# A graph network on one core: drains instead of matmul increments in both edge loops

## What was changed

In both edge loops no matmul or transpose carries a semaphore increment any more. Behind each group a TensorE drain, an instruction that waits until the engine's earlier work has ended, carries it. Waits, matmuls, their order and all other engines' work are as before; the dense layer between the loops is not touched.

```diff
--- before.py
+++ after.py
@@ -2165,7 +2165,7 @@
                     for piece in range(3):
                         ins = mm(ps[:, 0, k * D:(k + 1) * D], L0E["ohT"][:, s % 2, k * PART:(k + 1) * PART],
                                  L0E["win"][:, s, k // 2, piece * D:(piece + 1) * D], start=piece == 0, stop=piece == 2)
-                ins.then_inc(S("l0_pre"), 1)
+                pe.drain().then_inc(S("l0_pre"), 1)
 
             def pairs0(m, s):
                 pe.wait_ge(S("l0_joined"), m + 1)
@@ -2177,13 +2177,14 @@
                 for j in range(SLOT // 2):
                     ins = nc.tensor.transpose(ps[:, 1, j * PART:(j + 1) * PART],
                                               L0E["joined"][:, s % 2, j * PART:(j + 1) * PART], ident[:, :])
-                ins.then_inc(S("l0_preT"), 1)
+                pe.drain().then_inc(S("l0_preT"), 1)
 
             def msg0(m, s):
                 pe.wait_ge(S("l0_relu"), m + 1)
                 if not isinstance(m, int) or m >= 1:
                     pe.wait_ge(S("l0_scan"), m)
-                mm(ps[:, 2, 0:PAIRS_E], w_msg[:, :], L0E["pre"][:, s % 2, :], start=True, stop=True).then_inc(S("l0_msg"), 1)
+                mm(ps[:, 2, 0:PAIRS_E], w_msg[:, :], L0E["pre"][:, s % 2, :], start=True, stop=True)
+                pe.drain().then_inc(S("l0_msg"), 1)
 
             def turn0(m, s, related):
                 pe.wait_ge(S("l0_scan"), m + 1)
@@ -2194,7 +2195,7 @@
                 for j in range(SLOT // 2):
                     ins = nc.tensor.transpose(ps[:, 1, PAIRS_E + j * PART:PAIRS_E + (j + 1) * PART],
                                               L0E["scan"][:, s % 2, j * PART:(j + 1) * PART], ident[:, :])
-                ins.then_inc(S("l0_turn"), 1)
+                pe.drain().then_inc(S("l0_turn"), 1)
 
             def build0(n, s, pair):
 
@@ -2205,7 +2206,7 @@
                     at = (g % 2) * GROUP_COLS
                     ins = mm(ps[:, 4 + g // 2, at:at + HOT], ADJ["oh_low"][:, s % 2, g, :], ADJ["oh_hot"][:, s % 2, g, :],
                              start=True, stop=True)
-                ins.then_inc(S("l0_built"), 1)
+                pe.drain().then_inc(S("l0_built"), 1)
 
             def slot0(b, s):
                 n = b * DEPTH + s
@@ -2434,7 +2435,7 @@
                     pe.wait_ge(S("l2_joined"), n - 1)
                 for k in range(SLOT):
                     ins = mm(ps[:, s % 2, k * HID:(k + 1) * HID], L2E["ea"][:, s, k, :], w_e[:, :], start=True, stop=True)
-                ins.then_inc(S("l2_pre"), 1)
+                pe.drain().then_inc(S("l2_pre"), 1)
 
             def sum2(m, s, i):
                 pe.wait_ge(S("l2_relu"), m + 1)
@@ -2490,7 +2491,7 @@
                         pe.wait_ge(S("l2_added"), (m - 1) * 2)
                     for k in range(SLOT):
                         ins = mm(ps[:, 4 + s % 2, 0:HID], L2E["oh"][:, s, k, :], L2E["act"][:, s, k, :], start=k == 0, stop=k == SLOT - 1)
-                    ins.then_inc(S("l2_sum"), 1)
+                    pe.drain().then_inc(S("l2_sum"), 1)
 
                 for n in range(2 * SLOTS):
                     pre2(n, n % SLOTS, n // SLOTS, 1)
@@ -2514,7 +2515,7 @@
                             ins = mm(ps[:, 2 + k, o * 3 * D:(o + 1) * 3 * D], strip[:, o, h, :],
                                      NODE["pieces"][:, bass.ds(group * SRC_G + h, 1), :].rearrange("p o w -> p (o w)"),
                                      start=h == 0, stop=h == SRC_G - 1)
-                    ins.then_inc(S("l3_unit"), 1)
+                    pe.drain().then_inc(S("l3_unit"), 1)
 
                 def unit(g, i, j, part, first):
                     if j < UNITS:
@@ -2534,19 +2535,20 @@
                             nc.tensor.transpose(turned(PART, 6, k), NODE["m"][:, k, :], ident[:, :])
                         for k in range(2):
                             ins = nc.tensor.transpose(turned(D + 1, 6, 2 + k), NODE["hi"][:, k, :], ident[:, :])
-                        ins.then_inc(S("l2_mT"), 1)
+                        pe.drain().then_inc(S("l2_mT"), 1)
                     if j == 3:
                         pe.wait_ge(S("l2_mT_out"), p + 2)
                         pe.wait_ge(S("l2_x"), p + 1)
                         pe.wait_ge(S("l2_gT"), p + 1)
                         mm(ps[:, 7, 0:2 * PART], w_fold[:, :], NODE["mT"], start=True, stop=False)
-                        mm(ps[:, 7, 0:2 * PART], w3_h[:, :], NODE["hT"], start=False, stop=True).then_inc(S("l2_g"), 1)
+                        mm(ps[:, 7, 0:2 * PART], w3_h[:, :], NODE["hT"], start=False, stop=True)
+                        pe.drain().then_inc(S("l2_g"), 1)
                     if j == 5:
                         pe.wait_ge(S("l2_gT"), p + 2)
                         for k in range(2):
                             ins = mm(ps[:, 7, 2 * PART + k * D:2 * PART + (k + 1) * D], NODE["gT"][:, k * PART:(k + 1) * PART], w4[:, :],
                                      start=True, stop=True)
-                        ins.then_inc(S("l2_out"), 1)
+                        pe.drain().then_inc(S("l2_out"), 1)
                 cycles(pe, slot, node, unit)
 
                 def last_unit(t, k, count):
```

## What the kernel has to compute

```python
edge_index = jnp.stack([src, dst])
h = jnp.maximum(_layernorm(x, axis=-1), 0.0)
x = x + _L0_gnn_ref(h, edge_index, W1, b1, W2, b2)       # edge MLP on [x_i, x_j - x_i], segment_max over dst
h = jnp.maximum(_layernorm(x, axis=-1), 0.0)
x = x + _L1_gnn_ref(h, edge_index, W1_l, b1, W1_r, W2_l, b2, W2_r)   # two mean convolutions
h = jnp.maximum(_layernorm(x, axis=-1), 0.0)
x = x + _L2_gnn_ref(h, edge_index, edge_attr_32, W1, b1, W2, b2, W3, b3, W4, b4)
                                  # relu([x[row], edge_attr] @ W1 + b1) @ W2 + b2, scatter mean, node MLP
h = jnp.maximum(_layernorm(x, axis=-1), 0.0)
x = x + _L3_gnn_ref(h, src, dst, 12500)                  # segment_sum of h[src]
```

## The kernel as it stood

| | |
|---|---|
| time, median of 3 runs | 10000.79 us (10000.32 to 10006.38) |
| the profiled execution: span | 12939.9 us |
| busy over that span | PE 8498.5 us, PEld 7266.8, DVE 6149.8, ACT 2633.0, POOL 6080.9 |
| first loop, 1000 to 2000 us of the span | PE 493.38 us, DVE 594.60, ACT 340.03, POOL 540.85 (574 instructions), granted clock 0.66 |
| second loop, 9200 to 11000 us | PE 1386.94 us, DVE 796.76, ACT 211.44, POOL 1022.89 (1079 instructions), granted clock 0.69 |

### Profiler output for the unedited kernel

One profiled execution on the slowest core, in us unless ns is written; L12 is line 12 of the kernel. 1 busy time (PEld: TensorE's weight loads), 2 busy tenths in 40 slices (PEclk: granted clock), 3 DMA queues, 4 the chain that ended last, 5 costly groups with the idle time before them and its releaser, 6 DMA issues.

```text
span 12939.9 us, 217125 instructions
## 1 busy us (share of the span) xinstructions
PE 8498.5 (66%) x63586; PEld 7266.8 (56%) x63586; DVE 6149.8 (48%) x13020; ACT 2633.0 (20%) x6078; POOL 6080.9 (47%) x6411
## 2 busy tenths in 40 slices
PE   3454454444444445439999976677777777777778
PEld 3333333333333333328999975566666666666667
DVE  6555555556555665552012223444444444444445
ACT  2333333333333333320000001111111111111110
POOL 3555555555555555550000035555555555555553
PEclk8666666666666666669999975677767666766667
DMA  3444444444444444448999952333333333333346
GB/s 95 141 140 139 136 135 138 140 139 125 140 139 137 136 136 140 140 139 319 360 347 378 378 201 52 86 107 111 111 109 111 110 109 111 110 110 110 110 112 194
DMA packets 1111610, 1998.90 MB, mean 154 GB/s; under 512 B 424418, under 2 KB 833696, under 8 KB 1062577
## 3 DMA queue, kind: packets, MB, share of 16 engines
q1 hardware_dynamic: 879006, 1667.53, 38.3%
q0 software_dynamic: 205584, 317.44, 10.7%
q10 hardware_dynamic: 26626, 9.63, 0.3%
HBM read 1557.17 MB, written 436.69 MB: 154 GB/s over the span
## 4 chain that ended last, share of the span: by engine, by line
PE 36%; another core or an unknown queue 23%; issue 21%; DVE 13%; DVEq 3%; ACT 1%; DMA 1%; ACTq 0%; POOL 0%; SPq 0%; POOLq 0%
PE ps L2328 12%; PE ps L2492 4%; PE ps L2514 4%; PE ps L2206 4%; PE ps L2436 4%; DVE oh_hot L1432 3%; DVE oh L1311 2%; PE ps L2166 2%; PE ps L2178 2%; PE ps L2186 2%; DVE big L1427 1%; DVE l_part L1921 1%; PE ps L2195 1%; DVE big L1889 1%
## 5 line engine op out<-in xcount | busy, mean ns | idle before, releaser
L758 POOL DMA_INDIRECT rows<-q_table,idx x3125 | 2953.9, 945 | 2562.0 <-ACT idx L910 1596.0
L835 POOL DMA_INDIRECT rows<-r_table,idx x3128 | 2966.0, 948 | 2227.8 <-ACT idx L866 1312.6
L926 ACT CAST xh<-ps 128x784 f32 (+1 forms) x1568 | 1301.1, 830 | 3095.5 <-remote 1963.1
L2492 PE MATMUL ps<-act,oh 128*128 128x128 f32 x6256 | 1409.0, 385 | 733.6 <-issue 345.9
L1728 DVE TENSOR_TENSOR act<-ps,rows 128x512 f32<-128x512 f32 x782 | 539.1, 689 | 2759.8 <-remote 2241.8
L2492 PEld LDWEIGHTS ps<-act,oh 128*128 128x128 f32 x6256 | 1175.5, 276 | 918.7 <-issue 496.5
L2195 PE MATMUL ps<-ident,big 128*128 128x128 f32 x1564 | 471.1, 401 | 1856.4 <-issue 1855.0
L2328 PE MATMUL ps<-big,ring 128*128 128x192 bf16 x18144 | 1581.9, 246 | 12.8 <-DMA ring<-adjacency 12.3
L2328 PEld LDWEIGHTS ps<-big,ring 128*128 128x128 bf16 x18144 | 1549.5, 98 | 22.9 <-DMA ring<-adjacency 13.0
L2436 PE MATMUL ps<-w_e,ea 32*128 32x128 f32 x6256 | 1314.8, 356 | 269.2 <-issue 260.2
L2514 PE MATMUL ps<-big 128*128 (+1 forms) x8764 | 1260.6, 310 | 298.4 <-issue 275.9
(11 more groups left out here) (276 smaller groups left out, 8252.3 us busy)
## 6 DMA issues: line engine op xcount, KB each, us to landing
ring<-adjacency SPq DMA_DIRECT2D x202, 1792.0 KB
big<-adjacency SPq DMA_DIRECT2D x626, 448.0 KB, 7.8
ring<-adjacency SPq DMA_DIRECT2D x188, 1344.0 KB
adjacency<-xh SPq DMA_DIRECT2D x196, 896.0 KB
adjacency<-xh SPq DMA_DIRECT2D x196, 672.0 KB
rel_row<-edge_rel SPq DMA_DIRECT2D x391, 256.0 KB
scan_table<-big SPq DMA_DIRECT2D x391, 256.0 KB
big<-p_table SPq DMA_DIRECT2D x1564, 48.0 KB
```

The source lines that it names most:

```text
L758: nc.gpsimd.indirect_dma_start(out=rows0[:, s, k, :], out_offset=None, in_=q_table, in_offset=bass.IndirectOffsetOnAxis(idx[:, s, k:k + 1] ...
L835: nc.gpsimd.indirect_dma_start(out=rows[:, s, k, :], out_offset=None, in_=r_table, in_offset=bass.IndirectOffsetOnAxis(idx[:, s, k:k + 1], ...
L926: nc.scalar.copy(adj_out[:, bass.ds(b % 2, 1), :, at:at + HALF_G * GROUP].rearrange("p o h (g j) -> p g (o h) j", j=GROUP), built[:, :, 0: ...
L2492: ins = mm(ps[:, 4 + s % 2, 0:HID], L2E["oh"][:, s, k, :], L2E["act"][:, s, k, :], start=k == 0, stop=k == SLOT - 1)
```

## A guess before measuring

GpSimd's issue of gathers was taken to bound both edge loops, 3,875 plus 3,879, about 7,750 of 10,001 us. Drains would hide behind it, leaving some 10 us: 10,010 us predicted, range 9,985 to 10,260 us.

## Measured

Slower: a run takes 21.4% more time than it did.

The change takes 12165.72 us (median of 3 runs, 12100.72 to 12187.81) against 10000.79 us: ratio 1.2145, 95% interval [1.2097, 1.2193]. It is 2,165 us slower.

A forecast was written before the change was run, and what follows sets the result against it.

The forecast's parts named there:

- GpSimd's gathers set the pace: Both edge loops: GpSimd's issue of gathers sets the pace, 1.24 us each, about 4.97 us per slot of four.
- the size of a drain: Both edge loops: each added TensorE drain costs an estimated 0.1 to 0.2 us of emptied pipeline.
- The slot itself: First loop: TensorE is busy some 3.4 us a slot before the change, 4.0 to 4.6 us with six drains.
- the forecast of no change: Whole kernel: added gaps hide behind the gathers, only some 10 us remain; within 0.2%, chance 0.50.
- The second loop's headroom: Second loop: a TensorE slot takes about 3.4 us at the high clock, 3.7 to 4.0 with drains, below 4.97 us.
- The case named for the other side: Second loop: gaps keep a third of 782 slots at the low clock, adding 260 x 1.7 us; slower, chance 0.40.

## Review

### Why the prediction was wrong

**The main cause.** Each drain makes TensorE finish a group before its sequencer goes on to the next, and this costs about 0.49 us a time on TensorE's own path in the first loop, where the prediction had 0.1 to 0.2 us. Six of them lengthen a slot at the low clock from 3.67 to 6.61 us, past the 5.0 us of the four gathers that had set the pace. In the second loop about three of them, together with a granted clock that fell from 0.76 to 0.67, lengthen it from 5.0 to 6.0 us. With drains that carry nothing and the increments left on the matmuls the kernel took 11996.4 us, so 1,991 of the 2,165 us come from the drain itself and not from increments that arrive later.

**"GpSimd's gathers set the pace" was right.** With drains behind two of the six groups the chain of the first loop is gathers and their issue alone, at 5.0 us a slot, and the kernel took 10007.08 us, as without them (ratio 1.0002 [0.9992, 1.0012]). The waits of GpSimd's gathers (engine, line, waited for: us in total, times, longest) show how the pace changed hands. First that kernel from 1000 to 4000 us, then the kernel after from 1000 to 5000 us:

```profile
POOL rows L758 <- issue: 727.8, 2388, 0.3
POOL rows L758 <- ACT idx L910: 3.0, 10, 0.3
```

```profile
POOL rows L758 <- ACT idx L910: 1172.2, 570, 25.9
POOL rows L758 <- issue: 589.0, 1789, 1.7
```

The gathers wait for their indices (idx), which ScalarE writes behind its copies of the build groups' results, and these waited 3,109.8 us for the drain in the profile after.

**The step that failed is the size of a drain.** The prediction put it at 0.1 to 0.2 us of emptied pipeline, an estimate from no row; 0.49 us was measured in the first loop, and 0.38 us between two groups of eight in the second (start to start 2.38 us against 2.00 us at the low clock). The slot itself was nearly right, 3.4 us against 3.67. With 0.1 to 0.2 us it stays under 5.0 us (3.67 + 6 x 0.2 = 4.87), and the forecast of no change follows for the first loop; with 0.49 us it can't. The prediction counted the emptied pipeline alone and left out what had been hidden behind queued matmuls: the waits at the head of a group, the first weight load, and the drain instruction. In the trace the next group's weight load starts 0.61 us behind the end of the last one, and the matmuls of two groups, which had overlapped by 0.2 us, lie 0.22 to 0.34 us apart.

Three runs divide the 2,165 us. Where TensorE waited for its own increment instead of a drain, the kernel took 11216.1 us: 1,211 us come with the emptied engine, without a drain. Drains that carry nothing add 780 us to that. In the first loop, where the clock is 0.50 in all these kernels, they add at most 0.09 us apiece over the own wait, and a second drain behind each one adds 0.08 us apiece: this is what the instruction costs even when it has nothing to wait for. The division is not exact, since the own wait has a price of its own and adds instructions (222,660 in all against 217,125). The last 170 us, between drains that carry nothing and the change, stay open.

The Trainium skill, "TensorE: Matmul & The Clock Gate", section "Step-by-step: what each phase is for", says that the sequencer does not wait for a matmul to leave the array before it issues the next, so the way out of one is covered by the way in of the next. The traces agree: before, a group started about 0.2 us ahead of the modelled end of the one before it; with drains it starts 0.22 to 0.34 us behind it.

**The second loop's headroom was misjudged.** The prediction took a slot of 3.4 us at the high clock, 6.1 us at the low, and trusted that the clock would rise as needed. The profile of the kernel with two drains a slot in the first loop, whose second loop is as before the change, has the pace of the timed runs. There the matmul rows of the second loop fill 3,300 of 3,918 us at a mean granted clock of 0.76: 4.2 of 5.0 us a slot, so only 0.8 us were free, and three drains of about 0.4 us take 1.2 us. With the drains the clock fell to 0.67 rather than rose, and the matmul rows fill 3,909 us: by drains alone I would estimate 4.2 + 1.2 = 5.4 us a slot, and 6.0 us was measured. No run parts the drains from the clock here. From the first to the last gather this loop went from 3,918 to 4,687 us and the first loop from 3,908 to 5,242 us: 769 and 1,334 us of the 2,165.

**The case named for the other side had the right sign and too small a size.** It was that gaps keep the second loop at the low clock, for 10,450 us. The low clock came, but in the first loop above all: it was granted 0.50 over the whole loop, where the kernel with two drains a slot had 0.73. The low clock alone would not pass the gathers there (3.67 us is under 5.0 us). With six drains at the high clock I estimate 3.67 / 2 + 2.94 = 4.8 us, from the slot halved and the same loss, since in the second loop the loss was 0.38 us at the low clock and 1.47 - 1.08 = 0.39 us at the high one. By that estimate it takes both, the drains and the low clock they leave the engine at, to pass the gathers. No run had six drains at the high clock, so this stays argued.

**That the cost is a threshold is shown.** From the first to the last gather of the first loop, two drains of six cost nothing, the other four 449 us (4,357 against 3,908 us), all six 1,334 us. The kernel with the four took 10491.14 us, 485 us more than before; 10,350 to 10,550 us had been worked out from 3.67 + 1.92 = 5.59 us a slot. Linear in their number, the two would have cost over 400 us; they cost nothing alone and 885 us on top of the other four.

### What to carry to other kernels

A drain behind a group of matmuls costs more than the pipeline's tail: price it by what lay hidden behind the queued matmuls (head waits, first weight load, the instruction itself), here 0.4 to 0.5 us each, and leave the increment on the last matmul. To know whether an added cost off the critical path stays hidden, take the engine's slot at the low clock, add the cost per slot, and compare it with the slot of the engine that sets the pace. Where a profiled execution is much longer than the timed one, take its durations and not its headroom.

### What the runs showed of the hardware

- A drain on an engine that is already empty has a record of 13 ns, and yet 4,696 of them lengthened the first loop from 5,242 to 5,616 us, 0.08 us each.
- TensorE stayed at the low clock, 0.50, for the whole first loop with its matmul rows busy for 73% of it (six drains a slot) and for 80% (four drains), while with two drains, busy for 68%, it was granted 0.73. In these rows the higher clock does not go with the higher busy share; the same matmuls also last longer at the low clock.
